# A recommendation network in split single precision: high weights against high and low activations in one 512-column matmul

## The diff under test

For t2 and t3 strips the high weights are applied once to a 512-column operand that holds the high and the low activations side by side; its two halves of columns go to the two halves of a PSUM bank. A second matmul of 256 columns applies the low weights to the high activations and adds to the first half. ScalarE then copies the second half with the bias to `cross`, VectorE adds `cross` to the first half, ScalarE takes the Relu of the sum as the high part, and VectorE makes the low part from both. `h1` and `h2` are laid out so that the high and low columns of a block are neighbours. t1, t4, d2 and df keep three matmuls. The order of the steps stays.

```diff
-        h1 = sb("h1", [P, 2, 8, CHUNK], F32R)
-        h2 = sb("h2", [P, 2, 8, CHUNK], F32R)
+        h1 = sb("h1", [P, 8, 2, CHUNK], F32R)
+        h2 = sb("h2", [P, 8, 2, CHUNK], F32R)
+        cross = sb("cross", [P, CHUNK])
...
+def merged(step):
+
+    return step[0] == "strip" and step[2] in ("t2", "t3")
...
                     height, parts, _, _ = acc_target(step)
+                    if merged(step):
+                        main = result_at(step, now["acc"])
+                        dve.wait_ge(cross_read, now["merged"] + 1)
+                        nc.vector.tensor_tensor(main, main, cross[:], ALU.add).then_inc(acc_summed, 1)
...
-                    if with_bias(step):
+                    if with_bias(step) or merged(step):
                         nc.vector.scalar_tensor_tensor(parts[1], given, 0.0, parts[0].bitcast(F32),
                                                        ALU.max, ALU.subtract).then_inc(low_y, 1)
...
-                    if with_bias(step):
+                    if merged(step):
+
+                        nc.scalar.activation(cross[:], acc[:, number % ACCS, 1, :], ACT.Identity, bias=b
+                                             ).then_inc(cross_read, 1)
+                        act.wait_ge(acc_summed, now["merged"] + 1)
+                    if with_bias(step) or merged(step):
                         nc.scalar.activation(parts[0], source, ACT.Relu).then_inc(acc_read, 1)
...
+                        last = n == len(blocks) - 1
+                        if merged(step):
+
+                            nc.tensor.matmul(acc[:, now["acc"] % ACCS], strip[:, 0, k, :], given[:, :, k, :],
+                                             start=(n == 0), stop=False)
+                            mm = nc.tensor.matmul(result, strip[:, 1, k, :], given[:, 0, k, :], start=False, stop=last)
+                            continue
                         for a, b in ((0, 0), (0, 1), (1, 0)):
```

More of the change, by code:

```diff
@@ L177 @@
 HALVES = {"flip": (range(0, 4), range(4, len(FLIPS))), "regroup": (range(0, 2), range(2, len(REGROUPS)))}
-KINDS = ("spread", "stack", "acc", "split", "piece", "bank", "unit", "tile", "dense", "out")
+KINDS = ("spread", "stack", "acc", "merged", "split", "piece", "bank", "unit", "tile", "dense", "out")
+def merged(step):
+    return step[0] == "strip" and step[2] in ("t2", "t3")
 def counts(step):
@@ L186, in counts @@
     return {"spread": int(kind == "spread"), "stack": int(kind == "stack"),
-            "acc": int(kind == "strip"), "out": int(kind == "out"), "split": int(split),
+            "acc": int(kind == "strip"), "merged": int(merged(step)), "out": int(kind == "out"), "split": int(split),
             "piece": int(kind == "piece"),
@@ L326, in dlrm @@
         unit_zeroed = sem("unit_zeroed")
+        acc_summed = sem("acc_summed")
         wide_h = sem("wide_h")
@@ L340, in dlrm @@
         acc_read = sem("acc_read")
+        cross_read = sem("cross_read")
         out_read = sem("out_read")
@@ L353, in dlrm @@
         unit_done = sem("unit_done")
-        regions = {"x": x, "h1": h1, "h2": h2}
-        wide_regions = {n: regions[n][:].rearrange("p a (k o) w -> p a k (o w)", o=WIDE // CHUNK) for n in ("h1", "h2")}
+        regions = {"x": x, "h1": h1[:].rearrange("p k a w -> p a k w"), "h2": h2[:].rearrange("p k a w -> p a k w")}
+        wide_h1, wide_h2 = (h[:].rearrange("p k a w -> p (k a w)").rearrange("p (a k w) -> p a k w", a=2, w=WIDE)
+                            for h in (h1, h2))
         feats_flat = feats[:].rearrange("p g s j -> p (g s j)")
@@ L396, in blocks_in @@
                 if region == "h1":
-                    return odd_spread if odd else wide_regions["h1"]
-                return wide_regions["h2"][:, :, 2 * odd:2 * odd + 2, :]
+                    return odd_spread if odd else wide_h1
+                return wide_h2[:, :, 2 * odd:2 * odd + 2, :]
             return regions[region]
@@ L744, in _ @@
                                 result, strip[0:height, a, k, :], given[0:height, b, k, :],
-                                start=(n == 0 and (a, b) == (0, 0)),
-                                stop=(n == len(blocks) - 1 and (a, b) == (1, 0)))
+                                start=(n == 0 and (a, b) == (0, 0)), stop=(last and (a, b) == (1, 0)))
                     mm.then_inc(acc_done, 1)
```

## What the kernel has to compute

```python
fm = emb_table[jnp.arange(N_CAT)[None, :], cat_idx]        # 2048 x 26 x 128
h = jax.nn.relu(dense_x @ Wd1 + bd1)                       # 512
h = jax.nn.relu(h @ Wd2 + bd2)                             # 256
dense = jax.nn.relu(h @ Wdf + bdf)                         # 128
Z = jnp.concatenate([fm, dense[:, None, :]], axis=1)
S = jnp.einsum('bie,bje->bij', Z, Z)
x = jnp.concatenate([S[:, iu, ju], dense], axis=-1)        # 351 + 128
x = jax.nn.relu(x @ Wt1 + bt1)                             # t1: 1024
x = jax.nn.relu(x @ Wt2 + bt2)                             # t2: 1024
x = jax.nn.relu(x @ Wt3 + bt3)                             # t3: 512
x = jax.nn.relu(x @ Wt4 + bt4)                             # t4: 256
return jax.nn.sigmoid(x @ Wo + bo)
```

## The kernel as it stood

| quantity | before |
|---|---|
| time, median of 3 runs (lowest to highest) | 616.69 us (614.34 to 616.75) |
| span of the profiled execution | 615.0 us |
| PE busy | 564.8 us, 92% of the span |
| ScalarE (ACT) busy | 239.6 us, 39% |
| VectorE (DVE) busy | 214.7 us, 35% |
| GpSimd (POOL) busy | 396.9 us, 65% |
| matmuls of t2, t3, t4, d2 and df with weights in `wt` | 2232, 299.0 us busy |
| the same with weights in `wt_fourth` (t2 only) | 336, 43.6 us |
| gathers (L510) | 416, mean 952 ns, 126.5 us of idle before them put down to "issue" |
| PE's share of the chain that ended last | 44% |
| POOL's share of it | 40% |

### One profiled run, no edit

The page is one execution under the profiler, slowest core; times in us unless marked ns, Lnnn a source line. Parts: engine busy times, 40 slices in busy tenths (PEclk is TensorE's granted clock), DMA queues, the critical chain, the costliest instruction groups (busy, mean ns, idle before and its releaser), DMA issues.

```text
span 615.0 us, 18176 instructions
## 1 busy us (share of the span) xinstructions
PE 564.8 (92%) x8145; PEld 538.5 (88%) x8145; DVE 214.7 (35%) x493; ACT 239.6 (39%) x507; POOL 396.9 (65%) x421
## 2 busy tenths in 40 slices
PE   0997269989999899999999999999999999999997
PEld 0675269978899899999999999999999999999997
DVE  6764535632341333232333134133413232213111
ACT  1773524543432343243434243244424342424232
POOL 5777777777777777777777777777777777200000
PEclk9999669999999999999999999999999999999999
DMA  6655647995349343754367434933394437400420
GB/s 128 159 115 120 166 80 228 339 341 125 53 71 309 58 54 55 249 134 56 52 161 223 54 54 75 307 55 53 54 283 98 56 53 205 146 3 1 173 102 2
DMA packets 35604, 77.66 MB, mean 126 GB/s; under 512 B 8140, under 2 KB 24028, under 8 KB 30740
## 3 DMA queue, kind: packets, MB, share of 16 engines
q0 software_dynamic: 13312, 27.29, 27.3%
q1 hardware_dynamic: 21496, 49.01, 23.1%
q10 hardware_dynamic: 720, 0.21, 0.2%
HBM read 68.08 MB, written 8.40 MB: 124 GB/s over the span
## 4 chain that ended last, share of the span: by engine, by line
PE 44%; POOL 40%; issue 13%; DMA 1%; ACT 1%; DVE 1%; DVEq 0%
POOL gathered L510 40%; PE acc L743 36%; PE unit L799 3%; PE bank L782 3%; DMA gathered<-table,row_of 1%; PE bank L757 1%; PE unit L813 1%; ACT feats L679 1%; ACT h L650 0%; DVE feats L518 0%; ACT acc L651 0%; DVE feats L517 0%; ACT h L647 0%; DVE h L572 0%; DVE prods L525 0%
## 5 line engine op out<-in xcount | busy, mean ns | idle before, releaser
L510 POOL DMA_INDIRECT gathered<-table,row_of x416 | 396.2, 952 | 129.7 <-issue 126.5
L743 PE MATMUL acc<-h,wt 128*128 128x256 f32 (+1 forms) x2232 | 299.0, 290 | 2.1 <-DVE h L572 1.7
L743 PEld LDWEIGHTS acc<-h,wt 128*128 128x128 f32 x2232 | 277.9, 191 | 8.5 <-DVE h L572 2.5
L650 ACT ACTIVATE h<-acc,bias 128x256 fp32r<-128x256 f32 (+1 forms) x104 | 51.0, 490 | 236.9 <-PE acc L743 236.9
L572 DVE TENSOR_TENSOR h<-acc,h 128x256 fp32r<-128x256 f32 (+1 forms) x104 | 46.2, 445 | 272.5 <-ACT acc L651 257.9
L743 PE MATMUL acc<-x,wt 126*128 126x256 f32 (+2 forms) x768 | 99.0, 287 | 1.4 <-DVE x L557 1.3
L743 PEld LDWEIGHTS acc<-x,wt 126*128 126x128 f32 (+2 forms) x768 | 95.0, 194 | 2.2 <-DVE x L557 1.7
L782 PE MATMUL bank<-eye,gathered 128*128 128x128 f32 x416 | 53.4, 278 | 15.5 <-ACT feats L679 12.4
L782 PEld LDWEIGHTS bank<-eye,gathered 128*128 128x128 f32 x416 | 46.4, 142 | 19.3 <-issue 15.2
L799 PEld LDWEIGHTS unit<-feats 128*27 128x27 f32 x4096 | 43.8, 106 | 19.5 <-issue 8.2
L799 PE MATMUL unit<-feats 128*27 128x26 f32 x4096 | 52.0, 194 | 9.4 <-issue 7.0
(11 more groups left out here) (49 smaller groups left out, 193.4 us busy)
## 6 DMA issues: line engine op xcount, KB each, us to landing
wt<-split_t SPq DMA_DIRECT2D x21, 1024.0 KB, 6.7
raw<-w_t SPq DMA_DIRECT2D x17, 512.0 KB
split_t<-wt SPq DMA_DIRECT2D x8, 1024.0 KB, 10.4
wt_fourth<-split_t SPq DMA_DIRECT2D x8, 1024.0 KB, 6.0
gathered<-table,row_of POOLq DMA_INDIRECT x416, 3.4
raw<-w_d SPq DMA_DIRECT2D x1, 512.0 KB
feats<-xT SPq DMA_DIRECT2D x4, 104.0 KB
rows<-idx SPq DMA_DIRECT2D x1, 208.0 KB, 2.7
```

What stands on the lines that cost most here:

```text
L510: nc.gpsimd.indirect_dma_start(gathered[:, t % SLOTS, c, :], None, table, bass.IndirectOffsetOnAxis(row_of[:, t, c:c + 1], 0)).then_inc(ga ...
L650: nc.scalar.activation(parts[0], source, ACT.Relu, bias=b)
L743: mm = nc.tensor.matmul(result, strip[0:height, a, k, :], given[0:height, b, k, :], start=(n == 0 and (a, b) == (0, 0)), stop=(n == len(bl ...
```

## Expected

TensorE was taken as the bound in t2 and t3 once it has gathered rows, after 336 us: 4.9 us won less 2.4 us eviction gives 2.5 us, near 614.2; with a little more at the gathers 613.8 us, range 611.0 to 616.6.

## On the chip

Change in run time: +0.76%.

The changed kernel takes 620.1 us (median of nine runs, 618.44 to 625.64) against 616.69 us before (614.34 to 618.98): ratio 1.0076, 95% interval 1.0052 to 1.0099. It is slower by some 0.8%. The profiled executions lie at 616.7 and 615.0 us of span, so the two traces show 1.7 of the 3.4 us between the medians; the ratio stands for 4.7 us.

A forecast was written before the change was run, and what follows sets the result against it.

The forecast's parts named there:

- Where TensorE is bound, and that a strip saves 0.107 us by shedding 13 ns for each of eight matmuls: t2 and t3: TensorE bounds while it has gathered rows; 1.28 us saved a part, 10.3 us over 96 strips.
- up to 336 us TensorE waits for the gathers: Before 336 us, savings go into waiting for gathers; only about 46 strips come after, worth 4.9 us.
- the eviction costs 0.7 us a part: Second flip step and t4's opening: eviction grows from 1.26 to about 1.8 us; charged 2.4 us from 336 us on.
- The way to a slower end: ScalarE and VectorE deliver bank copies and stacks late, 1.5 us a part over the charge; ends near 619 us; slower: 0.09.

## Afterwards

### Why the prediction was wrong

It was forecast 613.8 us, a gain of 0.5%; the kernel took 620.1 us, 0.8% more than before, outside the range of 611.0 to 616.6.

**The main cause.** The second accumulator half has to be added back, and that makes the eviction (the operations that read a finished strip out of its accumulator) four operations that go to and fro between ScalarE and VectorE, 1.82 us instead of 1.26. In each part it is waited for twice: the flip's second step idles 0.79 us for ScalarE's late bank copies (0.28 before), and t4's first strip takes 2.15 us instead of 1.63. That is 1.0 us for a part. With the merged matmuls and the old eviction (the cross product not added) the kernel took 613.84 us, a ratio of 0.9939 to the kernel before; with three matmuls and the long eviction 625.51 us, 1.0148; with both 1.0076. So the eviction costs 1.4 to 1.5%, and the merged matmuls bring 0.6 to 0.7%. A second cause decides that they bring no more: beside GpSimd's gathers TensorE loses time in its small matmuls. Without most gathers the long eviction only cancels the gain, 609.1 us against 609.0.

**Where TensorE is bound, and that a strip saves 0.107 us by shedding 13 ns for each of eight matmuls.** The direction held, the size did not. In the last part, strips back to back come 2.83 us apart instead of 2.88. A pair of matmuls takes 347 ns, as forecast, in some strips and 353 in others, and the strips of a whole part win 0.6 to 0.9 us (0.7 on average) while gathers run, 0.85 to 1.1 us without them, not 1.28. The Trainium skill, "TensorE: Matmul & The Clock Gate", section "Back-to-back issue gap", gives N / 2.4 + 2.5 ns for an isolated matmul, by estimate 109 and 216 ns here, and a sustained figure of about 131 ns for 512 columns. The traces differ from both, 120 ns for 256 columns with new weights each time and 230 to 241 for 512, and the measurement decides.

**That up to 336 us TensorE waits for the gathers, so that gains and losses there do not count.** This is the step that failed. The kernel before waited for gathers 2.6 us in all. Without most of the gathers every part of it takes 65.25 us, and the 52 gathers of a part take 64.9: TensorE was the slower of the two by 0.3 us a part. A gain is cut off at the gathers' pace, but a loss is not, save for those 2.6 us. The prediction used the gathers as a cushion in both directions and counted the eviction for three and a half parts out of eight. With 1.0 us in seven parts and 0.5 in the last it is 7.5 us. Measured, with merged matmuls the long eviction costs 8.5 us by the ratios (6.3 by the medians), with three matmuls 9.1 (9.0).

**That the eviction costs 0.7 us a part.** Right in both places and in the mechanism; the term was too small, it measured 1.0.

**What was not foreseen.** The sum had no term for the pair products. A block of them, 64 small matmuls, loses time when GpSimd issues a gather at the wrong moment. Without 14 of the 16 tiles' gathers both kernels took the same, 609.0 and 609.1 us. There the strips' gain of about 1 us a part and the eviction's 1.0 us cancel. With gathers some of that gain doesn't come through: in the changed kernel blocks came 3.76 us apart, three gathers, instead of 3.64, most of them with a gap (38 of 44 took over 0.70 us, in the kernel before 14 of 44). These gaps go with the shorter strips, not with the eviction: with the merged matmuls and the old eviction it was 33 of 44, with three matmuls and the long one 11 of 42. With gathers of 96 rows, issued every 1.22 us, the pitch went to 3.68 us and the gaps were few, 8 of 41.

**The way to a slower end** named the mechanism, ScalarE and VectorE waiting on each other and late for bank copies and t4, and its 619 us are near the measured 620.1. That nearness is in part luck: it put 1.5 us a part over the charge into the last three and a half parts, where the waits came to 0.3 us over the charge, in all eight parts, with the gaps beside the gathers on top. The chance of 0.09 for a slower end fits the belief that gathers would absorb the losses of the first half.

**What stays open.** The traces show 1.7 of the 3.4 us between the medians (4.7 by the ratio); four of the nine runs of the changed kernel took 623 to 626 us, and none of them was profiled. A stray gap can make one part longer by several us (69.9 us for one part in the changed kernel with only a quarter of each row gathered), but that this is what those runs have was not seen. With three matmuls and the long eviction the trace is 9.2 us longer than that of the kernel before, and 3.6 of them are there before the first output unit, for a reason that was not found. How the issue of a gather reaches TensorE was not shown either, only that it isn't by the bytes moved; their number of packets was the same, 13312, with a quarter of each row. The Trainium skill, "DMA: Bandwidth & Descriptors", section "Terms", says that descriptors issued by GpSimd's software path are written to rings in SBUF; no run here shows whether that traffic is the link.

### What to carry to other kernels

Two matmuls merged into one save issue time on TensorE and may put an operation into the eviction; price the eviction where the next step waits for it (here twice in a part), not by busy time. A second engine with a pace of its own, just faster than the bottleneck, limits what can be won and absorbs little of what is lost (here the 2.6 us that were waited for it): before calling a stretch bound by it, compare both paces in us for one part. Where the saving is a tenth of a microsecond a strip, a new alignment with a periodic neighbour can take it back.

### What the runs showed of the hardware

- A block of 64 matmuls of 26 columns with their weight loads takes 0.667 us from start to next start, 10.4 ns each, if no gather is issued at the wrong moment; with one it took 0.69 to 0.91 us, in most cases with a gap of 0.04 to 0.2 us after some 45 matmuls. Gathers that start 0.25 to 0.65 us ahead of the block mostly leave it alone, those from 0.2 us ahead to 0.5 us behind mostly lengthen it, save in a band 0.17 to 0.28 us behind. It came with 128-byte pieces as with 512-byte ones.
- An indirect DMA of 128 rows occupies GpSimd 0.944 us and 0.30 us of issue, one of 96 rows 0.912 and 0.30: a quarter fewer rows saved 3% of it.
- An ACT-DVE-ACT-DVE chain on a 128x256 tile took 1.82 us against 1.26 us for ACT, ACT, DVE; ScalarE idled 0.50 us in it.
